# Reordering the work ahead of the first slot, with joins on changed columns only and Gram-product weight bounds

**Profiler page.** The page is one execution under the profiler, slowest core; times in us unless marked ns, Lnnn a source line. Parts: engine busy times, 40 slices in busy tenths (PEclk is TensorE's granted clock), DMA queues, the critical chain, the costliest instruction groups (busy, mean ns, idle before and its releaser), DMA issues.

```text
span 512.5 us, 13556 instructions
## 1 busy us (share of the span) xinstructions
PE 486.8 (95%) x5019; PEld 377.0 (74%) x5019; DVE 433.5 (85%) x1222; ACT 421.5 (82%) x787; POOL 211.2 (41%) x496
## 2 busy tenths in 40 slices
PE   7978988997999999999999999999998999999997
PEld 6867956775777777777877777777776788676775
DVE  5877789897997898898988899789879887888776
ACT  1585898896887889788888888889988988799994
POOL 7007730884078704882088506880388210000000
PEclk9889999999999999999999999999999999999999
DMA  7922212000200020100100020002000000000000
GB/s 200 308 78 80 63 31 47 3 22 12 48 22 22 8 53 1 43 3 17 42 22 22 12 48 22 22 3 59 1 22 1 12 2 22 1 3 1 22 3 21
DMA packets 32733, 18.24 MB, mean 36 GB/s; under 512 B 9884, under 2 KB 30748, under 8 KB 32668
## 3 DMA queue, kind: packets, MB, share of 16 engines
q1 hardware_dynamic: 32224, 17.19, 12.5%
q10 hardware_dynamic: 444, 0.20, 0.1%
HBM read 12.27 MB, written 5.12 MB: 34 GB/s over the span
## 4 chain that ended last, share of the span: by engine, by line
PE 69%; DVE 22%; issue 5%; ACT 4%; DMA 1%; DVEq 0%
PE bank L1559 25%; PE bank L1576 24%; DVE hp L1191 6%; DVE x_all L1168 2%; ACT hp L674 2%; DVE rk L1074 2%; PE bank L1473 2%; PE bank L1466 1%; PE bank L1480 1%; ACT w1f L670 1%; PE bank L1460 1%; PE bank L1318 1%; PE bank L1387 1%; PE bank L1444 1%; PE bank L1436 1%
## 5 line engine op out<-in xcount | busy, mean ns | idle before, releaser
L1559 PEld LDWEIGHTS bank<-w2p,hp 128*128 128x128 f16 x3072 | 190.4, 98 | 75.6 <-issue 13.5
L1559 PE MATMUL bank<-w2p,hp 128*128 128x128 f16 x3072 | 212.5, 219 | 10.5 <-DVE x_all L1168 8.3
L1191 DVE TENSOR_TENSOR hp<-w1f,hp 128x512 f16<-128x512 f32 x256 | 178.6, 698 | 44.4 <-ACT hp L674 41.7
L670 ACT ACTIVATE w1f<-bank,b1s 128x512 f32<-128x512 f32 x256 | 176.8, 690 | 47.1 <-PE bank L1576 35.7
L1576 PE MATMUL bank<-xp,w1p 128*128 128x512 f16 x768 | 207.6, 379 | 1.5 <-ACT hp L674 1.3
L674 ACT ACTIVATE hp<-bank,b1s 128x512 f16<-128x512 f32 x256 | 176.0, 688 | 0.0
L491 POOL TENSOR_TENSOR Yb<-Yb,Yt 128x120 f32<-128x120 f32 (+14 forms) x210 | 87.8, 418 | 16.4
L1576 PEld LDWEIGHTS bank<-xp,w1p 128*128 128x128 f16 x768 | 66.6, 98 | 37.8 <-ACT hp L674 3.8
L489 POOL TENSOR_TENSOR Yt<-Zb,Yb 128x120 f32<-128x120 f32 (+14 forms) x210 | 85.2, 406 | 16.5
L1168 DVE SCALAR_TENSOR_TENSOR x_all<-bank,gates,x_all 128x128 f32<-128x128 f32 x256 | 86.9, 342 | 1.1 <-PE bank L1559 0.7
L463 POOL TENSOR_TENSOR x_all<-Qs,x_all 128x512 f32<-128x512 f32 x6 | 8.5, 1422 | 127.2 <-ACT x_all L540 127.2
(11 more groups left out here) (233 smaller groups left out, 557.3 us busy)
## 6 DMA issues: line engine op xcount, KB each, us to landing
Zb<-lt_blocks SPq DMA_DIRECT2D x7, 512.0 KB, 4.5
x_all<-in_L_attn_out_dram SPq DMA_DIRECT2D x4, 512.0 KB, 6.2
w1f<-in_L_ffn_W_dram SPq DMA_DIRECT2D x1, 2048.0 KB, 13.0
w2f<-in_L_ffn_W_dram SPq DMA_DIRECT2D x8, 256.0 KB, 6.8
rk_rows<-rk SPq DMA_DIRECT2D x8, 256.0 KB, 2.3
out_dram<-x_all SPq DMA_DIRECT2D x7, 256.0 KB, 2.3
wkt<-rk_rows SPq DMA_DIRECT2D x6, 256.0 KB, 2.7
lt_blocks<-LT SPq DMA_DIRECT2D x28, 16.0 KB, 1.5
```

Of the source, the lines that this page charges most:

```text
L670: act.activation(hf[u % 2], bank[UP[u % 2]][:, :], ACT.Relu, bias=b1s[:, e, c:c + 1], scale=H_SCALE).then_inc(m["hf"], 1)
L1191: dve.tensor_tensor(hp[e % 2][:, 1, c, :], hf[u % 2], hp[e % 2][:, 0, c, :], ALU.subtract).then_inc(m["hlo"], 1)
L1559: ins = pe.matmul(dn(n, h, e, i), hp[e % 2][:, a, c, i * P:(i + 1) * P], w2p[:, w, e, c, :], start=(c == 0 and j == 0), stop=(c == FB - 1 ...
```

**Timings so far.**

| what | value |
|---|---|
| median of 3 runs | 514.58 us (514.45 to 514.64) |
| profiled execution, its own time | 514.25 us |
| its span | 512.5 us |
| TensorE busy | 486.8 us (95%) |
| VectorE busy | 433.5 us (85%) |
| ScalarE busy | 421.5 us (82%) |
| GpSimd busy | 211.2 us (41%) |
| first product of the first slot starts | 68.00 us |
| TensorE busy from 26.0 to 31.5 us, granted clock | 3.29 of 5.50 us, 0.79 |
| TensorE busy from 39.65 to 44.4 us, granted clock | 3.08 of 4.75 us, 1.00 |

**Task.**

```python
x = x + attention(layernorm(x))     # chunks of C = 64; W_write, W_read, W_alpha, W_beta, A_log, dt_bias
x = x + experts(layernorm(x))       # 8 experts, 128 -> 512 -> 128, relu, gates kept up to 0.8

# attention, per chunk (rk: rows over their norms, wk: rk shifted by one token)
cum   = cumsum(log_decay)
Lmask = tril(exp(cum[:, None] - cum[None, :]))
M     = tril(-(wk * beta) @ wk.T * Lmask, -1)
A     = inverse(eye - M)            # unit lower triangular
intra = tril(rk @ wk.T * Lmask, -1)
v_new = A @ (v * beta) - A @ (wk * beta * exp(cum)) @ S
o     = rk * exp(cum) @ S + intra @ v_new
S     = exp(cum[-1]) * S + (wk * exp(cum[-1] - cum)).T @ v_new
```

**Change tried.** All of it lies ahead of the first slot. The decay products (D) come ahead of the decay sums, and the transposed keys (`att_keys`) go from there into the first join. Per join, the mask, the second product and the addition cover only the 64 columns of a tile that change, and the second product goes to bank 4. The bound of W1 and W2 is taken from 64 products of 128x128 on TensorE, of the upper bf16 half of each float, put into joins 2 to 4 in six pieces, instead of eight passes of ScalarE. Statistics, moments and bias rows move on VectorE; the norms of blocks 1 to 3 move to joins 1 and 2, and the mask of group (0, 1) from join 1 to join 3. The base of x moves from VectorE to ScalarE. After the joins, new values, their products and the addition to x run in two halves.

```diff
-PIECES = 4
+BOUND = 16.0
@@ between of VectorE
                 if (k, part) == (1, 0):
+                    moments(1)
+                if (k, part) == (1, 1):
+                    norms(1, 0)
+                if (k, part) == (2, 0):
+                    norms(1, 1)
+                    norms(1, 2)
+                if (k, part) == (2, 1):
+                    att_intra(0, 0, ATT_FIRST[0])
+                if (k, part) == (3, 0):
                     att_lt(0, 1, ATT_FIRST[1])
-                if (k, part) == (1, 1):
+                if (k, part) == (4, 0):
                     att_intra(0, 1, ATT_FIRST[1])
-                if (k, part) == (2, 0):
-                    norms(1, 0)
-                if (k, part) == (2, 1):
-                    norms(1, 1)
-                if (k, part) == (3, 0):
-                    norms(1, 2)
-                if (k, part) == (4, 0):
-                    weight_bounds()
                 if (k, part) == (4, 1):
                     lengths(1)
                 if (k, part) == (5, 0):
+                    weight_bounds()
+                if (k, part) == (5, 1):
                     weight_tops()
@@ ahead of the joins, VectorE
             betas(0)
-            statistics(3)
-            moments(1)
-            bias_rows()
+            statistics(3, range(TILES))
@@ a join, VectorE
-                dve.tensor_tensor(Tn[h][:, :, :], tl(bk[0]), join[:, k, :].unsqueeze(1).to_broadcast([P, TILES, P]),
-                                  ALU.mult).then_inc(a["Tn"], 1)
+                dve.tensor_tensor(some(Tn[h], k), some(tl(bk[0]), k), some_mask(k), ALU.mult).then_inc(a["Tn"], 1)
...
-                    dve.tensor_tensor(X[h][:, :, :], tl(bk[1]), X[h][:, :, :], ALU.add).then_inc(a["X"], 1)
+                    dve.tensor_tensor(some(X[h], k), joined(k), some(X[h], k), ALU.add).then_inc(a["X"], 1)
@@ after the joins, VectorE
-            for i in range(TILES):
-                dve.tensor_scalar(xg(0, 0)[:, i, :], ...).then_inc(base_ready, 1)
+            bias_rows()
             weight_small()
             split_low(0)
-            att_x1(0, 0, ATT_FIRST[0][2], first=True)
+            link(dve.tensor_tensor(xg(0, 0)[:, 0:2, :], tl(ATT_FIRST[0][2])[:, 0:2, :], xg(0, 0)[:, 0:2, :], ALU.add))
+            for i in (0, 1):
+                dve.bn_stats(mst[:, i, :], xg(0, 0)[:, i, :])
+            dve.wait_ge(att[0]["O_ps"], 1)
+            dve.tensor_tensor(xg(0, 0)[:, 2:4, :], tl(ATT_FIRST[1][1])[:, 2:4, :], xg(0, 0)[:, 2:4, :], ALU.add)
@@ ScalarE
-            decays_exp(0)
-            act.wait_ge(exp_out, 5)
...
-            att_keys(0, 0, ATT_FIRST[0])
-            att_keys(0, 1, ATT_FIRST[1])
             att_dec(0, 0, ATT_FIRST[0])
+            att_dec(0, 1, ATT_FIRST[1])
             att_v(0, 0, ATT_FIRST[0])
-            att_dec(0, 1, ATT_FIRST[1])
             att_v(0, 1, ATT_FIRST[1])
-            pieces(*range(2 * PIECES))
+            decays_exp(0)
+            act.wait_ge(exp_out, 5)
+            att_keys(0, 0)
+            att_keys(0, 1)
+            for i in range(TILES):
+                base(0, 0, i)
@@ TensorE
-            for stage in (att_keys, att_gq):
-                for h in range(H):
-                    stage(0, h, ATT_FIRST[h])
-            decay_sums(0)
-            spin(10)
+            for h in range(H):
+                pe.wait_ge(att[h]["wkx"], 1)
+                att_gq(0, h, ATT_FIRST[h])
+            spin(7)
...
             for h in range(H):
                 att_v(0, h, ATT_FIRST[h])
+            decay_sums(0)
+            spin(5)
+            def weight_gram(w, lo, hi):
+                for c in range(lo, hi):
+                    ins = pe.matmul(gram[w], upper[w][:, c, :], upper[w][:, c, :], start=(c == 0), stop=(c == UNITS - 1))
...
@@ between of TensorE
-                if k < 4:
-                    spin(2)
+                if k == 1:
+                    att_keys(0, part)
+                if k in (2, 3, 4):
+                    q = 2 * (k - 2) + part
+                    weight_gram(q // 3, (0, 11, 22)[q % 3], (11, 22, UNITS)[q % 3])
                 if (k, part) == (4, 0):
                     turn_rk(1, 0)
                 if (k, part) == (4, 1):
                     turn_rk(1, 1)
+                if (k, part) == (5, 0):
+                    turn_rk(2, 0)
+                if (k, part) == (5, 1):
+                    alpha_beta(1, 0)
                     weight_tops()
-                if (k, part) == (5, 0):
-                    alpha_beta(1, 0)
-                if (k, part) == (5, 1):
-                    weight_spread()
-                    turn_rk(2, 0)
                 if (k, part) == (6, 0):
                     alpha_beta(1, 1)
+                    weight_spread()
@@ the second product of a join
-                        ins = pe.matmul(tl(bk[1])[:, i, :], XT[h][:, i, :], Tn[h][:, i, :], start=True, stop=True)
+                        ins = pe.matmul(bank[JOINED][:, half].rearrange("p (c w) -> p c w", w=1 << k), XT[h][:, i, :],
+                                        some(Tn[h], k)[:, i, :, :], start=True, stop=True)
```

More of the change, by code:

```diff
@@ L114, in preln_layer @@
         wmax = sb("wmax", [P, 8])
-        wsq = sb("wsq", [P, 2 * PIECES])
         wtop = sb("wtop", [8, 1])
@@ L138, in preln_layer @@
         xp = [sb(f"xp{h}", [P, 2, TILES, P], F16) for h in range(H)]
-        w2words = w2f[:, :, :, :].rearrange("p e c d -> p (e c d)")
-        squares = (w2p[:, :, :, :, :].rearrange("p a e c d -> p (a e c d)").bitcast(F32),
-                   w1p[:, :, :, :].rearrange("p a e f -> p (a e f)").bitcast(F32))
+        upper = [t.bitcast(BF16).rearrange("p (c k s) -> p c k s", k=P, s=2)[:, :, :, 1]
+                 for t in (w1f[:, :, :].rearrange("p e f -> p (e f)"), w2f[:, :, :, :].rearrange("p e c d -> p (e c d)"))]
         hf = [w1f[:, i, :] for i in range(2)]
@@ L182, in preln_layer @@
         ATT_FIRST = ((0, 1, 2), (4, 5, 6))
+        JOINED = 4
+        GRAM = 2 * G + 3 * (G - B)
+        gram = [bank[7][:, GRAM + P * w:GRAM + P * w + P] for w in range(2)]
+        grams = bank[7][:, GRAM:GRAM + 2 * P].rearrange("p (w c) -> p w c", w=2)
+        SPIN = slice(GRAM + 2 * P, 512)
         PREP, UP, DOWN = 3, (4, 5), (6, 7)
@@ L213, in preln_layer @@
                  "O_ps", "x1", "rows_out", "rows_in")} for h in range(H)]
-        att[0].update({k: sem("join_" + k) for k in ("tmp0", "XT0", "T_ps", "Tn", "XC_ps", "X", "turn_ps", "XT", "last_ps", "A")})
+        att[0].update({k: sem("join_" + k) for k in ("tmp0", "XT0", "T_ps", "Tn", "XC_ps", "X", "turn_ps", "XT", "last_ps", "A", "eye", "VN0", "vnew0", "O0")})
         w1_hi, w1_lo, w2_hi, w2_lo = sem("w1_hi"), sem("w1_lo"), sem("w2_hi"), sem("w2_lo")
@@ L245, in place, with some, some_mask @@
             return n * H + h - 1
+        def some(t, k, s=0):
+            return t[:, :, :].rearrange("p t (c s w) -> p t c s w", s=2, w=1 << k)[:, :, :, s, :]
+        def some_mask(k, s=0):
+            v = join[:, k, :].rearrange("p (c s w) -> p c s w", s=2, w=1 << k)[:, :, s, :]
+            return v.unsqueeze(1).to_broadcast([P, TILES, P // (2 << k), 1 << k])
+        joined = lambda k: bank[JOINED][:, 0:TILES * P // 2].rearrange("p (t c w) -> p t c w", t=TILES, w=1 << k)
         col = lambda t, n, h, i: t[:, bass.ds(n * B + (TILES * h + i), 1)]
@@ L560, in _ @@
             act.activation(Wc[:, :], bank[5][:, 0:P], ACT.Copy).then_inc(wT_sb, 1)
+            act.wait_ge(ident_ready, 1)
+            act.activation(XT[0][:, :, :], ident[:, :].unsqueeze(1).to_broadcast([P, TILES, P]), ACT.Copy).then_inc(att[0]["eye"], 1)
             for h in range(H):
@@ L571, in scaled, with att_keys @@
                 return ins
-            def att_keys(n, h, bk):
+            def att_keys(n, h):
                 act.wait_ge(att[h]["wkT_ps"], nth(n))
-                scaled(wkt, tl(bk[0]), "tail", n, h).then_inc(att[h]["wkt"], 1)
+                scaled(wkt, tl(TURN[0]), "tail", n, h).then_inc(att[h]["wkt"], 1)
             def att_rows(n, h):
@@ L690, in slot, with new_values @@
                             prep_at(stage, *back)
-            def pieces(*which):
-                for q in which:
-                    weight_squares(*divmod(q, PIECES))
+            def new_values(half):
+                act.wait_ge(att[0]["VN_ps" if half else "VN0"], 1)
+                for i in (2 * half, 2 * half + 1):
+                    ins = act.activation(vnew[0][:, i, :], tl((0, JOINED)[half])[:, i, :], ACT.Copy,
+                                         scale=col(sc["beta"], 0, 0, i))
+                ins.then_inc(att[0]["vnew" if half else "vnew0"], 1)
             def read_keys(n, h):
@@ L729, in _ @@
             high_1(0)
-            att_vnew(0, 0, ATT_FIRST[0][0])
+            new_values(0)
+            new_values(1)
             keep_rkT(3, 0)
@@ L754, in link, with statistics @@
                 dve.wait_ge(dve_link, count[0])
-            def statistics(n):
+            def statistics(n, part=range(B)):
```

(103 more changed lines are left out.)

8 lines of the change are left out of this document (removed).

**After the run.** The edit cost 1.5% of the run time.

The changed kernel takes 522.04 us (median, 520.65 to 523.07), the kernel before 514.52 us on the same chip: ratio 1.0147, 95% interval 1.0117 to 1.0177. It is slower by 1.5%, where 4.2 us less were forecast. A ratio is of the fast executions alone; those more than 1.5% above a kernel's fastest are left out of it. Its profiled execution took 520.65 us, with a span of 518.8 us, against 514.25 and 512.5 us.

What follows compares the result with a forecast made beforehand. Slots bound by TensorE and untouched, so only the head, a chain alternating between VectorE and TensorE, counts: 5.0 - 1.0 + 0.2 = 4.2 us won, giving 510.4 us, range 507.4 to 513.4 us; faster 0.86.

Steps and rivals of the forecast that it cites:

- the six joins lose 1.0 us: In the joins: narrower work wins 0.9 us a join, 5.4 us in six; 6.4 us are given back.
- the one for the late keys: In join 5: turned keys of block 2 arrive late; an unsized part of the 6.4 us given back.
- the clock rise earlier for the first join product: First join product, 2.08 us at a low clock: better fed, it should lose 0.9 us.
- Ahead of the joins: 5.0 us forecast: Ahead of the joins: about 4 us of VectorE work leaves, and the first join product loses 0.9 us; 5.0 us won.
- the exponential of the decay products in time: Ahead of the mask product: with the decay products earlier, their exponential should be there in time; no size of its own.
- The forecast start: First join product on TensorE: starts at 25.3 us instead of 29.37 us.
- The way to a slower kernel: Gram products, joins: at 215 ns each for the four-byte stride, 13.8 us, 9.3 more than counted, 519.7 us; slower 0.08.
- The halved second product: In each join on TensorE: the second product falls from 1.16 us to about 0.9 us.
- The halved mask and addition: In each join on VectorE: the addition of 0.69 us and the mask like it fall to about 0.37 us.
- a gain of 0.2 us: Behind the joins: working in halves wins what the bias rows cost, plus 0.2 us.
- the slots are not touched: In the slots: bound by TensorE and left alone by the change, so only the head counts, nearly one to one.

**Why the prediction was wrong.**

**The main cause.** Moving the mask product of group (0, 1) from join 1 to join 3 costs what the change lost. The changed kernel stood at 1.0147 times the time before (522.04 us); with the mask alone put back into join 1 it stands at 1.0003 (0.9971 to 1.0035). The kernel before with nothing but the late mask, and the product behind it, stands at 1.0103 (1.0077 to 1.0130). The mask feeds a chain off the path: four stores by SyncE, a wait, a spreading of 512 KB, and GpSimd's solving of the group's blocks. In the changed kernel the stores of the key rows of block 1 stand behind the spreading in SyncE's queue. They were issued from 42.45 us on, the first landed 4.62 us later, and only then could ScalarE make the keys of block 2, for which TensorE stood idle for 4.34 us. With the row stores issued ahead of the spreading, and nothing else changed, that idle time fell to 1.33 us and the kernel took 517.29 us, 1.0069 times the time before; so an early store gave back about half of the loss, and what was left came with a wait in slot one (below).

**The step that failed.** The prediction let the six joins lose 1.0 us: 5.4 us won by narrower work, and 6.4 us given back for Gram products, moments and norms, late keys of block 2 and late weight scales. Measured, the joins lost 6.1 us. Up to the mask of join 5 they won 1.4 us; from that mask (44.64 us) to the end of the last addition (59.19 us) it was 14.55 us, where it had been 7.05 us (48.40 to 55.45 us), 7.5 us more. The term that failed is the one for the late keys. The two parts of the 6.4 us that the prediction sized, 4.5 us for the Gram products and about 3 us for moments and norms, already come to 7.5 us, so the sum leaves nothing for the keys; it names them as late, gives no reason, and does not follow the moved mask to SyncE's queue.

**The clock was left out.** The prediction let the clock rise earlier for the first join product and charged nothing for a later fall. Behind the idle 4.34 us the granted clock was 0.52 for 6.6 us, and it was 0.54 again from 59.2 to 66.6 us. From the turn of the keys of block 2 (their transposition on TensorE) to the first slot it was 25.58 us; at clock 1.00 it was 20.26 us with the row stores first, and 19.65 us with dummy products put into the wait. So the fallen clock cost 5.3 to 5.9 us. With the dummies the keys were turned 1.49 us later, yet the first slot started 4.44 us earlier, and the kernel took 518.32 us. The Trainium skill, in "TensorE: Matmul & The Clock Gate", Part 1 ("What's actually happening"), says that the array's clock is set by how busy it has been recently. The trace agrees here: 0.52 after the idle stretch, 1.00 where dummy products filled it. From 17 to 22 us the clock was 0.51 though TensorE was busy for all of the 5.00 us; why is open.

**Ahead of the joins: 5.0 us forecast, 2.4 us measured** (the mask of join 1 at 29.10 instead of 31.49 us). The first join product did fall from 2.08 to 1.06 us, and VectorE's work did leave the path. But the prediction had the exponential of the decay products in time, and the mask product of group (0, 0) waited 1.94 us for it. The operand of the decay products was ready at 20.16 us, but seven dummy products stood ahead of them on TensorE, and at clock 0.51 these lasted until 22.22 us: the decay products came only 0.56 us earlier than before (22.78 us). In an execution of the kernel with the mask put back, at clock 1.00 in that stretch, the decay products started at 19.83 us and the first join product at 25.83 us, 0.5 us from the 25.3 us of the forecast. The forecast start was near the truth at full clock only.

**The joins up to the fifth** won 1.4 us (3.76 less 2.39 us), though the Gram products, moments and norms were in them. The Gram products cost 0.072 us each, as priced. The way to a slower kernel that the prediction named, 215 ns for each Gram product because of its stride of four bytes and 519.7 us in all, did not happen, and that 519.7 us lies near the measured 522.04 us is chance. Its price was also misread: 215 ns is the mean length of one float load, while 132 of them keep the engine busy for 17.8 us, 0.135 us each. The halved second product was taken at 0.9 us and measured 1.00 to 1.10 us, from 1.16: half the columns saved at most 0.16 us. The halved mask and addition were taken at 0.37 us and measured 0.42 us, from 0.69.

**Behind the joins** a gain of 0.2 us was forecast, and 2.7 us were lost (the last addition to the first slot: 12.55 us before, 15.27 us after). For 7.4 of these 15.27 us the clock was 0.54; with the mask put back, at clock 1.00, it was 12.42 us.

**The forecast of 510.4 us** was met only by the kernel with the mask put back, in its best executions (510.59 and 510.70 us, mean clock 0.997). That is not yet the forecast gain of 4.2 us: on the same chip the kernel before, at a mean clock of 1.000, took 512.66 to 513.32 us, so the gain near full clock is 2 to 2.7 us. In the profiled execution of 512.03 us the first slot started 3.74 us early, but in the slots TensorE waited 2.71 us for VectorE just before 115.67 us, as it does for 2.70 us in the kernel before, and behind this wait the clock was 0.66 over 5 us where it had stayed at 1.00: 1.65 us were lost there. Another execution, of 516.71 us, lost as much at the same place. The median of 515.18 us, no better than before, comes with low clocks: at a mean clock of 0.987 this kernel took 515.0 to 515.3 us and the kernel before 516.7 and 516.9 us, but 9 of its 12 executions had 0.987 or less, and 2 of the 17 of the kernel before.

**The second cost of the late mask** shows in slot one, and there the premise failed that the slots are not touched. When the row stores went first, the first slot started at 65.79 us, 2.2 us ahead of the kernel before, but TensorE then idled 4.87 us in slot one for a copy that GpSimd makes behind the solving, and the clock fell to 0.52 behind it; the kernel took 517.29 us. In the kernel before with the late mask alone the first slot started at 67.53 us, no later than before, and the same wait was 3.07 us: its loss lies behind the head. In the changed kernel the late head hid this wait. Taking one stall away uncovered the next, with the same source.

**What stays open.** Why the clock differs from one execution of a kernel to the next isn't settled: the stretch from 17 to 22 us had 0.80 in the profile before, 0.51 after, and 0.56 to 1.00 in the other kernels, and the same waits of 1.33 and 2.7 us were followed by a fall in some executions and by none in others. The count of executions at a low mean clock says that the changed order has them more often; which part of it does this wasn't tested. With the turn of block 2's keys moved behind the first product of join 6 the kernel took 520.09 us, and no usable trace says why it won so little. The Gram products were not taken out alone.

**What to carry to other kernels.**

Before a small operation is moved to a later gap of its own engine, follow its result: here 1.1 us of VectorE work, two joins later, held up a DMA queue with unrelated stores behind it, and a solving of about 25 us on GpSimd. In this kernel the start of a long chain off the path belonged early, though putting it back into join 1 cost TensorE a wait of about 1 us there. And a wait on TensorE is to be priced with what the clock does behind it: here 4.3 us of waiting was followed by 5.3 to 5.9 us that the low clock cost. Dummy products have a price of their own: seven of them, at the low clock, held the decay products up by 2.1 us here.

**What the runs showed of the hardware.**

The same kernel, after the same idle time of 1.33 us on TensorE (the profiles of 512.03 and 516.71 us have it, with the mask put back), ran on at granted clock 1.00 in one execution and fell to 0.56 within a few microseconds in another. After an idle time of 2.70 to 2.72 us in the slots the clock stayed at 1.00 in the profiles of the kernel before and of the changed kernel, and was 0.66 over 5 us in both profiles of the kernel with the mask put back; from the end of that wait to the next router product it was 6.9 us in the first two and 8.6 us in the others. Ten executions of the kernel with the mask put back lie between 510.6 and 518.1 us, in the order of their mean clock (0.997 to 0.980).

Two stores of 256 KB of key rows, the first issued 0.1 us behind the issue of the spreading of 512 KB on SyncE's queue, landed after 4.6 and 4.7 us, where the shortest such store takes 2.3 us in the same trace. The Trainium skill, in "DMA: Bandwidth & Descriptors", section "Queues, rings and completion order", says that the transfers of one issuing engine share its rings and that each DMA engine takes their descriptors in order. The 4.62 us agree with that; no run here tells waiting in order from sharing the engines' rate.

TensorE took bf16 operands out of every second half word of a float tensor at 0.072 us a product of 128x128, close to packed f16 (212.5/3072 = 0.069 us). A float product of 64 columns took 0.25 to 0.28 us a tile (1.00 to 1.10 us for four), against 0.29 us for 128 columns.
